# Row copies in block order in a layer-normalising two-layer kernel, with GpSimd's preparation held back

## The chip, the cores and the metric

The kernel runs on one core of a Trainium2 chip. The metric is device time in microseconds (us), the median of several runs. The engines are TensorE (PE in the profile, its weight loads PEld), VectorE (DVE), ScalarE (ACT), GpSimd (POOL) and SyncE (SP, which only issues DMAs here).

## What is computed

Eight batches of 128 token rows and 512 text rows, each row 1024 wide, go through the same two layers. `h` is the row matrix, the layer norms have no learned scale.

```python
h = _L0_tok_ref(log_dt, x, B, inv_A_real, A_imag, 1024)             # S4D kernel, 8 x 128 rows
h = concatenate([h, _L0_txt_ref(char_codebook, x_txt)], axis=1)     # + 8 x 512 rows of trigram codes
h = h + _L0_attn_ref(_layernorm(h), weight, mask)                   # 1024 x 1024, block-masked
h = h + _L0_ffn_ref(_layernorm(h), base_packed, scales, w_ortho)    # 1024 x 1024, dequantised
```

The text rows are a decayed running sum (`DECAY` = 0.95) of trigrams of code words. The token rows come from complex exponentials of the parameters.

## The kernel before

**Tiles.** The 5120 rows are worked in 40 tiles of 128 rows. A tile has number `i = 4 g + j`: `g` is 0 to 7 for the text batches and 8 and 9 for the token rows, `j` is 0 to 3. Every matrix product is three matmuls of 16-bit parts (high by high, high by low, low by high), so one tile is 48 matmuls of 512 columns for layer 1 (L412 to L414) and 48 for layer 2 (L429 to L431).

**Start.** Before the first full tile the weights are built. DVE masks the eight row blocks of w1 (L965) between steps of the text encoding (L862, L877, L886, L893), ACT squares and centres them, PE turns them, ACT and DVE split them in two parts (L633, L843). Then the same is done for w2, with the first two tiles interleaved.

**The rows of a tile.** The encoded columns are turned by the DMA into `h_rows`, in eight blocks `a` of 128 features `b`: feature number `8 b + a` lies at block `a`, place `b`. `rows_high` on ACT (L641) scales the high part into `hrow[j]` in the order of the features, so it writes without gaps and reads with a step of one block row (512 bytes). `rows_low` on DVE (L1034) adds the low part, read with the same step, and sums the row. `std(0, ..)` on ACT (L649) squares the rows into `z`, which is only a place to put the squares. After five small operations (L993 to L1002) `residual` on DVE (L1044), once for each half of 512 features, adds the scaled layer-1 product out of `psA` to `hrow[j]`. `std(1, ..)`, `normalised` (L727, into `z`), its 16-bit high part (L731) and `z_low` (L1026) give the input of layer 2, which the DMA turns. `finish` (L1021) adds layer 2, and the row tile is stored from `hrow[j]`.

**Order.** Each engine runs its own queue in program order and the waits are written out by hand. `whole` lays out the tiles: batch 0 written out, a loop over batches 1 to 5, and batches 6 to 9 written out. In the text tiles two slots of encoding on ACT and DVE stand ahead of `rows_high` and `rows_low`; in the tiles of the last part nothing does.

**GpSimd.** It prepares the token rows. A first part (from L1272 to L1293, which signals `base_ready`) starts once the parameters are there (`tok_taken`). A second part waits for all of w2 (`w_lo[1]`, L1296), needs two sines from ACT (L754, L755, in tile 1) and a reciprocal from DVE (L1141, in tile 1), and then makes eight groups of heads. `group_of` says in which tile PE multiplies a group (L449); ACT copies it out and DVE takes its maximum in the same tile.

Of the kernel before, what the change touches and what calls it, by code (L numbers as in the profile page):

```python
# [26 lines left out]
P = 128  # L27
# [19 lines left out]
def fusion_kernel(nc, x, x_txt, log_dt, B, inv_A_real, A_imag, codebook, weight, mask,  # L47
                  packed, scales, ortho, out):
    CH, H, N, _ = x.shape
    NB, T = x_txt.shape  # L50
# [15 lines left out]
    with ExitStack() as ctx:  # L66
# [176 lines left out]
        def group_of(g, j):  # L243

            if not isinstance(g, int):
                return g - 1 if j == 3 else None
            return {(NB - 2, 1): NB - 3, (NB - 2, 3): NB - 2, (NB - 1, 1): NB - 1}.get((g, j))

        def whole(eng, tile):

            for j in range(TILES):
                tile(0, j)
            with eng.Fori(1, NB - 2) as g:
                for j in range(TILES):
                    tile(g, j)
            for g in range(NB - 2, NBT):
                for j in range(TILES):
                    tile(g, j)
# [346 lines left out]
        def _(act):  # L605
# [30 lines left out]
            def rows_high(g, q, j, i, col):  # L636

                for half in range(2):
                    act.wait_ge(h_turned[half], 32 * (q + 1))
                after(act, stored[j], 16 * g)  # L640
                act.activation(hrow[j].rearrange("p (b a) -> p b a", a=KT),  # L641
                               h_rows[0][:, :, j % 2, :].rearrange("p a b -> p b a"), ACT.Identity,
                               scale=rowscale[:, col:col + 1]).then_inc(hhi_ready, 1)

            def std(l, i, j):

                act.wait_ge(mean_of_rows[l], i + 1)
                after(act, zlo_ready, i)
                act.activation(z[:, :], hrow[j][:, :], ACT.Square, bias=row_mean[l][:, 0:1],  # L649
                               accum_out=row_var[l][:, 0:1]).then_inc(var_ready[l], 1)  # L650
                act.wait_ge(var_ready[l], i + 1)
                act.activation(ln[l][:, 5:6], row_var[l][:, 0:1], ACT.Sqrt, bias=eps[:, :], scale=1.0 / D)\
                    .then_inc(std_ready[l], 1)
# [43 lines left out]
            def tile(g, j):  # L697
# [49 lines left out]
                std(1 if tile00 else 0, i, j)  # L747
# [3 lines left out]
                if tile01:  # L751

                    act.wait_ge(base_ready, 1)
                    act.activation(zr, tmp[0], ACT.Sin)  # L754
                    act.activation(zi, tmp[0], ACT.Sin, scale=0.5).then_inc(sines, 1)  # L755
# [39 lines left out]
                if not tile01:  # L795
                    if not ahead:
                        slot_in(3)
                    slot_out(3)
                if next_span(g, j) is not None:
                    for e in (-2, -1):  # L800
                        keep_chars(next_span(g, j), e)
# [5 lines left out]
        def _(dve):  # L807
# [221 lines left out]
            def rows_low(j, i, col):  # L1029

                dve.wait_ge(hhi_ready, i + 1)
                rows = hrow[j].rearrange("p (b a) -> p b a", a=KT)
                low_rows = h_rows[1][:, :, j % 2, :].rearrange("p a b -> p b a")
                dve.scalar_tensor_tensor(out=rows, in0=low_rows, scalar=rowscale[:, col:col + 1],  # L1034
# [3 lines left out]
            def residual(i, j, h):  # L1038
# [4 lines left out]
                part = hrow[j][:, h * HD:(h + 1) * HD]  # L1043
                dve.scalar_tensor_tensor(out=part, in0=psA[:, h, :], scalar=ln[0][:, 4:5], in1=part,  # L1044
# [52 lines left out]
            def tile(g, j):  # L1097
# [15 lines left out]
                slot_in(0)  # L1113
                if first and j == 1:
# [22 lines left out]
                if first and j == 1:  # L1137
                    residual(i, j, 1)

                    dve.wait_ge(base_ready, 1)  # L1140
                    dve.reciprocal(norm[:, :], norm[:, :]).then_inc(norm_ready, 1)  # L1141
# [69 lines left out]
        def _(pool):  # L1211
# [60 lines left out]
            pool.wait_ge(tok_taken, 3)  # L1272
            flat = ein[:, :, :].rearrange("p a b -> p (a b)")
# [22 lines left out]
            pool.wait_ge(w_lo[1], 2 * KT)  # L1296
# [120 lines left out]
```

## Time and profile before

| What | us |
|---|---|
| Runs shown | 1001.98, 999.97, 996.75 |
| Median of these | 999.97 |
| The profiled execution | 997.17 |
| Its span, first to last instruction | 995.5 |

| Engine | Busy us | Share |
|---|---|---|
| PE | 917.0 | 92% |
| DVE | 728.7 | 73% |
| ACT | 478.6 | 48% |
| POOL | 381.0 | 38% |

The page's line of 40 slices (25 us each) shows PE at 9 tenths or more from the seventh slice to the last but one. The first six read 3, 2, 8, 4, 6, 8. So the time divides into a start, in which PE is often idle, and a long rest in which it is not. A matmul's own duration overlaps its neighbour's, so busy time of PE is read from its sum and not from count times mean.

### The profile page before, as it was taken

What the parts mean: (1) busy time and instruction counts of PE and PEld (TensorE: products, weight loads), DVE (VectorE), ACT (ScalarE), POOL (GpSimd) and SP (SyncE); (2) the same over time, 40 slices, a digit from 0 to 9 for tenths busy, and PEclk for the clock granted to TensorE, in tenths of its full rate; (3) what the DMA queues carried; (4) which work ended last, traced back from release to release, by engine and by line L of the source; (5) the groups of instructions that cost most, each with busy time, mean ns of one, the idle gap of its engine ahead of it and who ended that gap; (6) DMA issues with size and microseconds to landing.
All of it is one profiled execution on the core that took longest, in us unless ns stands there. A gap on an engine that the chain in (4) does not pass through costs nothing.

```text
span 995.5 us, 14416 instructions
## 1 busy us (share of the span) xinstructions
PE 917.0 (92%) x4434; PEld 453.2 (46%) x4434; DVE 728.7 (73%) x1549; ACT 478.6 (48%) x780; POOL 381.0 (38%) x492
## 2 busy tenths in 40 slices
PE   3284689999999999999999999999999999999997
PEld 2152444444544454454445445454545444444443
DVE  7978989888788778778876887797888445445342
ACT  3685554454444444454444454444544545545431
POOL 3860069995390076019205800859592000000000
PEclk9997699999999999999999999999999999999999
DMA  8841132423224341422243332333222352224412
GB/s 273 271 142 32 23 70 53 80 64 70 69 66 88 83 90 43 88 63 68 63 93 69 81 84 68 70 64 70 64 64 64 66 126 64 64 64 78 112 43 64
DMA packets 184554, 81.47 MB, mean 82 GB/s; under 512 B 171840, under 2 KB 175040, under 8 KB 184512
## 3 DMA queue, kind: packets, MB, share of 16 engines
q1 hardware_dynamic: 184512, 80.94, 34.0%
q8 instruction: 22, 0.36, 0.1%
q14 instruction: 20, 0.16, 0.1%
HBM read 18.00 MB, written 20.97 MB: 39 GB/s over the span
## 4 chain that ended last, share of the span: by engine, by line
PE 64%; DVE 20%; ACT 8%; issue 5%; DMA 1%; SPq 1%; DVEq 0%; ACTq 0%
PE psA L412 10%; PE psA L414 10%; PE psA L413 10%; PE psB L431 10%; PE psB L429 10%; PE psB L430 10%; DVE hrow L1034 3%; ACT z L649 3%; PE psT L449 3%; DVE s_lo L893 2%; DVE s L886 2%; ACT hrow L641 2%; DVE prod L877 1%; PE psG L404 1%; DVE prod L862 1%
## 5 line engine op out<-in xcount | busy, mean ns | idle before, releaser
L412 PE MATMUL psA<-w_hi,s_hi 128*128 128x512 f16 x640 | 243.1, 380 | 3.1 <-DVE w_lo L843 3.1
L413 PE MATMUL psA<-w_lo,s_hi 128*128 128x512 f16 x640 | 243.1, 380 | 0.0
L414 PE MATMUL psA<-w_hi,s_lo 128*128 128x512 f16 x640 | 243.1, 380 | 0.0
L429 PE MATMUL psB<-w_hi,z_hi 128*128 128x512 f16 x624 | 237.3, 380 | 2.0 <-DVE w_lo L843 1.9
L430 PE MATMUL psB<-w_lo,z_hi 128*128 128x512 f16 x624 | 237.5, 381 | 0.0
L431 PE MATMUL psB<-w_hi,z_lo 128*128 128x512 f16 x624 | 237.3, 380 | 0.0
L649 ACT ACTIVATE z<-hrow,row_mean 128x1024 f32<-128x1024 f32 x80 | 92.1, 1151 | 206.1 <-DVE row_mean L1014 109.7
L618 ACT ACTIVATE s_hi<-s 128x256 f16<-128x256 f32 x160 | 66.1, 413 | 120.4 <-DVE s L886 118.9
L1034 DVE SCALAR_TENSOR_TENSOR hrow<-h_rows_lo,rowscale,hrow 128x1024 f32<-128x1024 f16 x40 | 89.6, 2239 | 31.7 <-ACT hrow L641 31.4
L893 DVE TENSOR_TENSOR s_lo<-s,s_hi 128x256 f16<-128x256 f32 x160 | 98.7, 620 | 16.2 <-ACT s_hi L618 16.0
L1363 POOL TENSOR_TENSOR zg<-zp,ones 128x80 f32<-128x80 f32 x16 | 8.4, 525 | 254.9 <-PE psT L449 254.8
L641 ACT ACTIVATE hrow<-h_rows_hi,rowscale 128x1024 f32<-128x1024 f16 x40 | 83.2, 2080 | 29.8 <-DMA h_rows_lo<-s_lo 24.0
L414 PEld LDWEIGHTS psA<-w_hi,s_lo 128*128 128x128 f16 x640 | 62.8, 98 | 75.8 <-issue 0.6
L412 PEld LDWEIGHTS psA<-w_hi,s_hi 128*128 128x128 f16 x640 | 62.9, 98 | 75.2 <-DVE w_lo L843 4.8
L431 PEld LDWEIGHTS psB<-w_hi,z_lo 128*128 128x128 f16 x624 | 61.2, 98 | 74.1 <-issue 0.8
L1021 DVE SCALAR_TENSOR_TENSOR hrow<-psB,ws,hrow 128x512 f32<-128x512 f32 x80 | 59.1, 739 | 48.6 <-PE psB L431 48.6
L429 PEld LDWEIGHTS psB<-w_hi,z_hi 128*128 128x128 f16 x624 | 61.2, 98 | 71.7 <-DVE w_lo L843 4.5
L413 PEld LDWEIGHTS psA<-w_lo,s_hi 128*128 128x128 f16 x640 | 62.8, 98 | 67.6 <-issue 0.6
L877 DVE SCALAR_TENSOR_TENSOR prod<-prod,cs,psG 128x256 f32<-128x256 f32 x128 | 61.3, 479 | 42.9 <-ACT chars L613 27.9
L430 PEld LDWEIGHTS psB<-w_lo,z_hi 128*128 128x128 f16 x624 | 61.2, 98 | 64.5
L613 ACT ACTIVATE chars<-psG 128x256 f32<-128x256 f32 x128 | 46.3, 375 | 77.0 <-PE psG L404 76.6
L404 PE MATMUL psG<-hot,cb 128*128 128x258 f16 x160 | 43.7, 290 | 36.4 <-issue 15.0
(205 smaller groups left out, 1245.3 us busy)
## 6 DMA issues: line engine op xcount, KB each, us to landing
out<-hrow SPq DMA_DIRECT2D x39, 512.0 KB, 3.0
tok<-in_L_attn_weight SPq DMA_DIRECT2D x8, 512.0 KB, 6.6
tok<-in_L_ffn_w_ortho SPq DMA_DIRECT2D x6, 512.0 KB, 4.2
w_hi<-in_L_ffn_base_packed SPq DMA_DIRECT2D x1, 2048.0 KB, 10.7
s<-in_L_attn_mask SPq DMA_DIRECT2D x3, 512.0 KB, 6.3
z_parts<-in_L_attn_mask SPq DMA_DIRECT2D x3, 512.0 KB, 6.4
idx<-in_x_txt SPq DMA_DIRECT2D x8, 129.0 KB, 3.2
idx<-in_x_txt SPq DMA_DIRECT2D x8, 128.0 KB, 3.5
```

The lines of the kernel that those rows point to most:

```text
L412: pe.matmul(psA[:, h, :], hi, wh, start=(k == 0), stop=False)
L413: pe.matmul(psA[:, h, :], hi, wl, start=False, stop=False)
L414: mm = pe.matmul(psA[:, h, :], lo, wh, start=False, stop=(k == KT - 1))
L429: pe.matmul(psB[:, h, :], z_cols[0][:, k, :], wh, start=(k == 0), stop=False)
L430: pe.matmul(psB[:, h, :], z_cols[0][:, k, :], wl, start=False, stop=False)
L431: mm = pe.matmul(psB[:, h, :], z_cols[1][:, k, :], wh, start=False, stop=(k == KT - 1))
L618: act.activation(s_hi[par][:, d, :], columns(par, d), ACT.Copy).then_inc(hi_ready, 1)
L641: act.activation(hrow[j].rearrange("p (b a) -> p b a", a=KT), h_rows[0][:, :, j % 2, :].rearrange("p a b -> p b a"), ACT.Identity, scale=r ...
L649: act.activation(z[:, :], hrow[j][:, :], ACT.Square, bias=row_mean[l][:, 0:1], accum_out=row_var[l][:, 0:1]).then_inc(var_ready[l], 1)
L877: dve.scalar_tensor_tensor(out=prod[:, :], in0=prod[:, :], scalar=cs[:, 9:10], in1=psG[:, d % 2, 2:CW + 2], op0=ALU.add, op1=ALU.mult)\
L893: dve.tensor_tensor(s_lo[par][:, d, :], columns(par, d), s_hi[par][:, d, :], ALU.subtract)\
L1034: dve.scalar_tensor_tensor(out=rows, in0=low_rows, scalar=rowscale[:, col:col + 1], in1=rows, op0=ALU.mult, op1=ALU.add, accum_out=row_sum ...
```

## The change

Six edits, all on the order and the buffers of work; no operation is added or taken out.

- `rows_high` and `rows_low` write into `z` in block order, so they read and write without gaps.
- `std(0, ..)` reads `z` and puts its squares into `hrow[j]`.
- `residual` reads the rows from `z` with a step of 128 elements (512 bytes) and writes `hrow[j]` in the order of the features.
- `rows_high` now waits until `z_low` of the tile before has read `z` (`zlo_ready`); the wait for the store of `hrow[j]` moves to `std(0, ..)`.
- All of GpSimd's preparation waits for w2. The reciprocal moves from tile 1 to tile 4 (behind its first encoding slot on DVE), the two sines from tile 1 to the end of tile 4 on ACT.
- The groups 0 to 2 are multiplied one batch later, and `whole` writes out batches 0, 1 and 5 to 9 and loops over 2 to 4.

```diff
         def group_of(g, j):
             if not isinstance(g, int):
-                return g - 1 if j == 3 else None
-            return {(NB - 2, 1): NB - 3, (NB - 2, 3): NB - 2, (NB - 1, 1): NB - 1}.get((g, j))
+                return g - 2 if j == 3 else None
+            return {(NB - 3, 1): NB - 5, (NB - 3, 3): NB - 4, (NB - 2, 1): NB - 3, (NB - 2, 3): NB - 2,
+                    (NB - 1, 1): NB - 1}.get((g, j))
         def whole(eng, tile):
-            for j in range(TILES):
-                tile(0, j)
-            with eng.Fori(1, NB - 2) as g:
+            for g in range(2):
                 for j in range(TILES):
                     tile(g, j)
-            for g in range(NB - 2, NBT):
+            with eng.Fori(2, NB - 3) as g:
+                for j in range(TILES):
+                    tile(g, j)
+            for g in range(NB - 3, NBT):
...
-                after(act, stored[j], 16 * g)
-                act.activation(hrow[j].rearrange("p (b a) -> p b a", a=KT),
-                               h_rows[0][:, :, j % 2, :].rearrange("p a b -> p b a"), ACT.Identity,
+                after(act, zlo_ready, i)
+                act.activation(z.rearrange("p (a b) -> p a b", a=KT), h_rows[0][:, :, j % 2, :], ACT.Identity,
                                scale=rowscale[:, col:col + 1]).then_inc(hhi_ready, 1)
-            def std(l, i, j):
+            def std(l, i, j, g=0):
                 act.wait_ge(mean_of_rows[l], i + 1)
-                after(act, zlo_ready, i)
-                act.activation(z[:, :], hrow[j][:, :], ACT.Square, bias=row_mean[l][:, 0:1],
+                if l == 0:
+                    after(act, stored[j], 16 * g)
+                rows, squared = (z[:, :], hrow[j][:, :]) if l == 0 else (hrow[j][:, :], z[:, :])
+                act.activation(squared, rows, ACT.Square, bias=row_mean[l][:, 0:1],
...
-                if tile01:
-                    act.wait_ge(base_ready, 1)
-                    act.activation(zr, tmp[0], ACT.Sin)
-                    act.activation(zi, tmp[0], ACT.Sin, scale=0.5).then_inc(sines, 1)
...
+                if isinstance(g, int) and (g, j) == (1, 0):
+                    act.wait_ge(base_ready, 1)
+                    act.activation(zr, tmp[0], ACT.Sin)
+                    act.activation(zi, tmp[0], ACT.Sin, scale=0.5).then_inc(sines, 1)
...
                 dve.wait_ge(hhi_ready, i + 1)
-                rows = hrow[j].rearrange("p (b a) -> p b a", a=KT)
-                low_rows = h_rows[1][:, :, j % 2, :].rearrange("p a b -> p b a")
-                dve.scalar_tensor_tensor(out=rows, in0=low_rows, scalar=rowscale[:, col:col + 1],
+                rows = z.rearrange("p (a b) -> p a b", a=KT)
+                dve.scalar_tensor_tensor(out=rows, in0=h_rows[1][:, :, j % 2, :], scalar=rowscale[:, col:col + 1],
                                          in1=rows, op0=ALU.mult, op1=ALU.add,
                                          accum_out=row_sum[0][:, 0:1]).then_inc(hrow_ready, 1)
...
-                part = hrow[j][:, h * HD:(h + 1) * HD]
-                dve.scalar_tensor_tensor(out=part, in0=psA[:, h, :], scalar=ln[0][:, 4:5], in1=part,
+                part = hrow[j][:, h * HD:(h + 1) * HD].rearrange("p (b a) -> p b a", a=KT)
+                rows = z.rearrange("p (a b) -> p b a", a=KT)[:, h * (P // 2):(h + 1) * (P // 2), :]
+                dve.scalar_tensor_tensor(out=part, in0=psA[:, h, :].rearrange("p (b a) -> p b a", a=KT),
+                                         scalar=ln[0][:, 4:5], in1=rows,
                                          op0=ALU.mult, op1=ALU.add, accum_out=row_sum[1][:, h:h + 1])\
...
                 slot_in(0)
+                if isinstance(g, int) and (g, j) == (1, 0):
+                    dve.wait_ge(base_ready, 1)
+                    dve.reciprocal(norm[:, :], norm[:, :]).then_inc(norm_ready, 1)
...
                     residual(i, j, 1)
-                    dve.wait_ge(base_ready, 1)
-                    dve.reciprocal(norm[:, :], norm[:, :]).then_inc(norm_ready, 1)
...
             pool.wait_ge(tok_taken, 3)
+            pool.wait_ge(w_lo[1], 2 * KT)
             flat = ein[:, :, :].rearrange("p a b -> p (a b)")
...
-            pool.wait_ge(w_lo[1], 2 * KT)
             exp(tmp[5], tmp[3], tmp[1], tmp[2], tmp[4])
```

## Rows read from the trace of the kernel before

**Rows 1.** The page: the span, and the busy time of each engine.

```profile
span 995.5 us, 14416 instructions
PE 917.0 (92%) x4434; PEld 453.2 (46%) x4434; DVE 728.7 (73%) x1549; ACT 478.6 (48%) x780; POOL 381.0 (38%) x492
```

**Rows 2.** Busy time by stretch: length, then PE, PEld, DVE, ACT, POOL, clock, DMA.

```profile
16.70:49.80 33.10, 8.54 (x35) 5.89 (x34) 33.06 (x67) 22.12 (x38) 26.94 (x45) 1.00 0.86 305
...
102.50:131.70 29.20, 22.47 (x112) 13.86 (x111) 27.18 (x51) 16.18 (x27) 0.04 (x1) 0.75 0.15 23
...
157.50:180.50 23.00, 20.46 (x95) 9.24 (x95) 21.30 (x41) 9.63 (x16) 21.52 (x19) 1.00 0.30 69
...
303.00:349.30 46.30, 45.85 (x219) 21.70 (x218) 36.06 (x83) 22.90 (x37) 0.00 (x0) 1.00 0.30 71
```

**Rows 3.** Waits of PE: in total, times, longest, in us.

```profile
PE psG L404 <- DVE prod L877: 4.6, 6, 2.0
...
PE psB L429 <- DMA U<-z_parts: 1.7, 1, 1.7
```

**Rows 4.** Time line of DVE at the start: beginning, us, line, operation, tiles.

```profile
17.82 0.68 DVE L886 TENSOR_TENSOR_SCAN s<-decay,prod 128x256 f32<-128x256 f32 x1
...
35.51 0.68 DVE L886 TENSOR_TENSOR_SCAN s<-decay,prod 128x256 f32<-128x256 f32 x1
...
43.88 0.68 DVE L886 TENSOR_TENSOR_SCAN s<-decay,prod 128x256 f32<-128x256 f32 x1
44.48 1.20 DVE L965 SCALAR_TENSOR_TENSOR tok<-tok,bmask 128x1024 f32<-128x1024 f32 x1
...
47.06 1.10 DVE L886 TENSOR_TENSOR_SCAN s<-decay,prod 128x256 f32<-128x256 f32 x1
48.08 1.67 DVE L965 SCALAR_TENSOR_TENSOR tok<-tok,bmask 128x1024 f32<-128x1024 f32 x1
...
62.20 2.04 DVE L1034 SCALAR_TENSOR_TENSOR hrow<-h_rows_lo,rowscale,hrow 128x1024 f32<-128x1024 f16 x1
...
102.52 1.98 DVE L1034 SCALAR_TENSOR_TENSOR hrow<-h_rows_lo,rowscale,hrow 128x1024 f32<-128x1024 f16 x1
...
108.75 0.55 DVE L1141 RECIPROCAL norm<-norm 128x64 f32<-128x64 f32 x1
```

**Rows 5.** Groups by form over the whole span: busy, mean ns of one, idle before.

```profile
L649 ACT ACTIVATE z<-hrow,row_mean 128x1024 f32<-128x1024 f32 x80 | 92.1, 1151 | 206.1 <-DVE row_mean L1014 109.7 <-DVE row_mean L1010 96.4
...
L641 ACT ACTIVATE hrow<-h_rows_hi,rowscale 128x1024 f32<-128x1024 f16 x40 | 83.2, 2080 | 29.8 <-DMA h_rows_lo<-s_lo 24.0 <-issue 5.7
...
L1044 DVE SCALAR_TENSOR_TENSOR hrow<-psA,ln,hrow 128x512 f32<-128x512 f32 x80 | 57.8, 749 | 19.6 <-PE psA L414 16.3 <-DVE ln L1002 0.2
```

**Rows 6.** Time line of ACT: the first sine and the reload of the square root.

```profile
107.62 0.74 ACT L754 ACTIVATE zp<-U 128x640 f32<-128x640 f32 x1
...
132.20 1.28 ACT L652 ACT_TABLE_LOAD   x1
```

**Rows 7.** Time line of POOL: first part, first and last; second part, first; group 0, last.

```profile
19.15 0.62 POOL L1249 TENSOR_SCALAR ein<-ein 128x128 f32<-128x128 f32 x1 [14.54 <-ACT C L668]
...
65.61 0.32 POOL L1293 TENSOR_TENSOR norm<-norm,U 128x64 f32<-128x64 f32 x1
...
131.66 0.72 POOL L1249 TENSOR_SCALAR Yb<-Yb 128x640 f32<-128x640 f32 x1 [65.73 <-DVE w_lo L843]
...
138.69 2.66 POOL L1250 TENSOR_SCALAR Yb<-U 128x640 f32<-128x640 f32 x1
...
236.36 1.32 POOL L1387 COPY Yb<-Y 64x1024 f32<-64x1024 f32 x1
```

**Rows 8.** Time line of PE: its wait at the end of tile 3.

```profile
180.53 0.41 PE L404 MATMUL psG<-hot,cb 128*128 128x258 f16 x2 [2.02 <-DVE prod L877]
```

**Rows 9.** Busy time in the 6 us behind that, columns as in Rows 2.

```profile
180.00:186.00 6.00, 5.47 (x19) 2.37 (x20) 4.40 (x8) 2.40 (x6) 5.12 (x12) 0.72 0.24 46
```

**Rows 10.** Time line of DVE, tile 4: the last of its first encoding slot.

```profile
186.58 0.82 DVE L886 TENSOR_TENSOR_SCAN s<-decay,s,prod 128x256 f32<-128x256 f32 x1 [0.23 <-DVE prod L877]
```

More of the change, by code:

```diff
@@ L745, in tile @@
                     slot_out(0)
-                std(1 if tile00 else 0, i, j)
+                std(1 if tile00 else 0, i, j, g)
                 if tile00:
```

## The prediction

> **What bounds the kernel now.** I read the page first: PE is busy 917 of 995.5 us [rows 1]. Then the busy time by stretch. In a stretch of the loop PE is busy 45.85 of 46.30 us while DVE has 36.06 and ACT 22.90 [rows 2]: there PE is the bound, and a shorter copy of rows on ACT or DVE can give back at most the 0.45 us that PE is idle. The start is the opposite. In the masking of w1 DVE is busy 33.06 of 33.10 us and PE 8.54; in the building of w2 DVE has 27.18 of 29.20 and PE 22.47 [rows 2]. The chain of waits runs through DVE there, so what DVE loses or saves counts in full. Last I read the waits of PE. After the start they are few: six waits for an encoding product of DVE, the longest 2.0 us, and one of 1.7 us for the last turned rows [rows 3]. The longest one stands at the end of tile 3 [rows 8]. The granted clock is 0.72 in the 6 us behind it [rows 9]; a part of them ran at the lower of the two levels (1.2 against 2.4 GHz), which cost (1 - 0.72) x 6 = 1.7 us more. That wait is worth 3.7 us. So the change can win in two places only: the start, and the first tiles behind it.
>
> **GpSimd held back, at the start.** POOL now works from 19.15 to 65.93 us, beside the masking and the building of w1 [rows 7]. DVE's scan begins a step at 17.82, 35.51, 43.88 and 47.06 [rows 4]. The first four steps take 17.69 us, the next two 8.37, that is 4.42 and 4.19 each; four steps at the second pace would take 0.95 less. In the last step the scan takes 1.10 in place of 0.68 and the mask 1.67 in place of 1.20 [rows 4], 0.89 together. With POOL silent I take back 0.95 + 0.89 = 1.84 us. The bounds are 0.9 (only the last step, if something else sets the pace of the others) and 2.4 (some of it again in the building of w1).
>
> **The copies without gaps.** Nothing in the trace reads the two parts without gaps into `z`; the nearest row is the mask on DVE, two sources in SBUF, 1024 elements, no gaps: 1.20 [rows 4]. `rows_low` has 2.04 and 1.98 in tiles 0 and 1 [rows 4]. The copy so loses 0.84 and 0.78. On ACT 2.080 becomes about 1.151, the square of the same size [rows 5]; at the start that isn't on the path, since DVE arrives later, and it counts nothing. In tile 0 the 0.84 is on the path, as ACT's square waits for the row's mean and the rest of w1's split stands behind it.
>
> **The residual with a step.** Its 512 elements now come from SBUF with the step that the copies had. The step costs 0.78 for 1024 elements in `rows_low`, so 0.39 for 512, twice per tile. It can cost nothing, if the product out of PSUM sets the pace of its 0.749 us [rows 5], and at most another 0.75, if it doubles the whole. I take 0.39, as the same step was read in the copies. Per tile DVE so saves nothing: -0.78 + 0.78. In tile 1 both are on the path to PE's turning of w2, and I count 0 (bounds -0.8 and +0.7). In tile 0 the residual lies beside ACT's squares, which are later, and its 0.39 is hidden. In the full tiles the residual has to be done before PE comes back to the same half of `psA`, most of a tile later; hidden. In tile 39 the second residual is on the path: PE's wait of 1.7 for the last rows [rows 3] grows by 0.4.
>
> **Reciprocal and sines.** The reciprocal leaves tile 1, where DVE is the bound: -0.5, from its 0.55 with the overlap of the next instruction [rows 4]. The sines leave tile 1 too. They stand on ACT ahead of w2's split, which waits for DVE, so they themselves count nothing; but they make ACT load the square root again, 1.28 us at 132.20 [rows 6], between the second norm of tile 1 and the instruction for which PE waits. -1.28.
>
> In tile 4 the same work comes back: two loads and two sines, 2 x 1.28 + 2 x 0.74 = 4.0 us of ACT. Queued behind them are the code words and the square root of tile 5, and DVE's products wait for those. ACT is half idle there [rows 2], so I count it at 0 by itself and put it into the wait of tile 5 below. The reciprocal in tile 4 waits for `base_ready`, and all of DVE's tile stands behind it. The first part takes 65.93 - 19.15 = 46.8 us and would start at 131.66 less what the start has won by then (1.84 + 0.84 + 0.5 = 3.2), so it ends at 175.3. DVE comes there at 187.40 [rows 10] less 4.5 and less the 3.7 of tile 3: 179.2. It is clear by 3.9 us. The groups are not late either: group 0 is ready at 237.7 now [rows 7], later by 46.8 that is 281, and it is wanted a batch (some 90 us) later than now.
>
> **The first full tiles.** With POOL's second part DVE has 21.30 us of work in the 23.0 of tile 3; at the share of the quiet loop (36.06 of 46.30) it would be 17.9 [rows 2]. The stretch is 3.4 us per tile. The first part cost 1.84 us over the 33 us of the masking, some 1.2 per tile. Now the first part lies beside tiles 2 and 3, DVE is earlier by about 2 x 2.2 = 4.4 us at the end of tile 3, and the 2.02 us of wait and the 1.7 of the clock go. What is late next is tile 5, the next odd tile: the second part now lies beside tiles 4 and 5, with the sines. DVE comes into it without the delay from the start. I take half of the old loss there, 1.9, and so a gain of 3.7 - 1.9 = 1.8; the bounds are 3.7 (no wait) and 0 (the whole wait again).
>
> **Waits and queues that move.** `rows_high` waits for `z_low` of the tile before. In the text tiles it stands behind an encoding slot whose scan DVE makes after that `z_low`, so the wait is over when ACT comes to it. In the last tiles no slot stands ahead, and it waits about a microsecond on an engine that is half idle, while the copy itself is 0.93 shorter: 0. The store's wait moves later in the tile: 0. SP issues nothing in another order. The loop has three rounds in place of five; PE's 0.45 us of idle time in a half round [rows 2] allows at most 0.5 for that, and I count none.
>
> **Sum.** Start: 1.84 + 0.84 + 0 + 0.5 + 1.28 = 4.5. Tiles 3 and 5: 1.8. Last tile: -0.4. Together -5.9 us. The profiled execution took 997.17 (span 995.5 and 1.7 around it), so 991.3 on that footing. The runs before differ by 5.2 among themselves, and their median of 999.97 is 2.8 above the profiled one; against the median the forecast is 994.1.
>
> **Rivals.**
> - The wait comes back whole in tile 5. For it: the stretch of 3.4 a tile is the same, and ACT's 4.0 us are new. Against it: DVE starts without a delay. Gain 4.5 - 0.4 = 4.1, time 995.9; with a microsecond or two more from the sines 997 to 998.
> - The wait vanishes. For it: DVE no longer waits for the longer copy on ACT in the quiet tiles. Gain 4.5 + 3.7 - 0.4 = 7.8, time 992.2, and 991 with the bounds of the start.
> - The change doesn't do what it says: the copies cost the same without gaps, the residual costs more. Then tile 0 wins nothing and tile 1 loses 0.8: 4.5 - 0.84 - 1.56 + 1.8 - 0.4 = 3.5, time 996.5.
> - Slower: DVE is blocked for whole instructions of POOL in tiles 4 and 5. The second part's instructions last up to 2.66 us [rows 7], and a tile has ten DVE instructions with two sources in SBUF (four scans, four low parts, `rows_low`, `z_low`). If each waited half of such an instruction, the stretch would be 13.3 us a tile in place of 3.4. Over the 38 us of this part, 1.7 tiles, that is 22.6; DVE's idle time (10.2 in two tiles, 8.7 in 1.7) takes a part, and 13.9 are left for PE, 15.6 with the clock. Against the gain of 7.8 the kernel would be 7.8 slower, 1007.8. It decides from a stretch of some 9 a tile. Against it stands that the same instructions stretched tile 3 by 3.4 only.
>
> By the Trainium skill, page SBUF — State Buffer, section SBUF: two separate sides, a GpSimd instruction and a DVE instruction with two SBUF inputs exclude each other, and the loser blocks for the whole instruction of the other. The trace agrees in kind: the scan goes from 0.68 to 1.10 beside POOL [rows 4], and the residual, with one source in PSUM, stays at a mean of 749 ns over all 80 [rows 5]. Taken by the letter for each meeting this rule gives the last rival.
>
> **How the numbers follow.** The forecast (994.1) has 0.45, the whole wait 0.28, no wait 0.15, copies not quicker 0.05, slower 0.07. Half a per cent is 5.0 us, about what a measurement of this kernel can tell from no change. The forecast stands 0.9 beyond that, so about two thirds of its chance count as faster, all of the third case and little of the second: faster 0.50, same 0.43, slower 0.07. The range goes from 987 (no wait, upper bounds of the start, and the 2.8 by which runs differ from the median) to 1000 (the whole wait with the sines, and the same 2).
>
> **What would show it.** In the profile after: steps of 4.19 us in the masking throughout; L1034's successor near 1.2 and the copy on ACT near 1.15; L1044's near 1.14; no table load between the norms of tile 1; no wait of 2 us at the end of tile 3, and PE's first full tile 4.5 us earlier. The forecast is wrong if the wait of PE in tile 5 is 2 us or more with a lower clock behind it, or if DVE waits for `base_ready` in tile 4.

## The result and the profile after

| | Before | After |
|---|---|---|
| Median, us | 998.93 (4 runs) | 984.89 (4 runs, 983.74 to 985.48) |
| Ratio, 95% interval | | 0.9856, 0.9841 to 0.9872 |
| The profiled execution | 997.17 | 983.74 |
| Its span | 995.5 | 982.0 |

The kernel is faster by 14.0 us, or 1.4%, of which 13.5 us show between the two profiled executions. The forecast was 994.1 with a range from 987 to 1000, so the time lies below the range.

The page of the changed kernel, its span and its engines, against [rows 1]:

```profile
span 982.0 us, 14053 instructions
PE 913.5 (93%) x4434; PEld 453.1 (46%) x4434; DVE 717.2 (73%) x1549; ACT 445.1 (45%) x780; POOL 368.7 (38%) x492
```

DVE has 11.5 us less work and ACT 33.5 less, and PE the same number of instructions. The busy times don't say where the 13.5 us of span went. The groups by form of the changed kernel answer to [rows 5] (busy us, mean ns of one, idle before):

```profile
L1047 DVE SCALAR_TENSOR_TENSOR hrow<-psA,ln,z 128x512 f32<-128x512 f32 x80 | 85.9, 1100 | 23.2 <-PE psA L416 20.8
L1036 DVE SCALAR_TENSOR_TENSOR z<-h_rows_lo,rowscale,z 128x1024 f32<-128x1024 f16 x40 | 64.7, 1616 | 19.8 <-ACT z L643 19.7
L652 ACT ACTIVATE hrow<-z,row_mean 128x1024 f32<-128x1024 f32 x40 | 46.0, 1149 | 65.9 <-DVE row_mean L1013 65.9
...
L643 ACT ACTIVATE z<-h_rows_hi,rowscale 128x1024 f32<-128x1024 f16 x40 | 45.7, 1143 | 36.1 <-DMA h_rows_lo<-s_lo 32.5 <-DVE z_parts L1029 3.5
```

ACT's copy takes 1.143 in place of 2.080, the residual 1.100 in place of 0.749, and DVE's copy has a mean of 1.616 with 1.27 where GpSimd is silent (the 61.10 row below).

To place the gain I cut the span at three points: the first mask of w1 on DVE, the first layer-1 matmul of tile 2, and that of tile 6. DVE's time line of the kernel before (beginning, us, instruction) at the first of these, at the integer pass over w1, and at two points in the loop that are needed below:

```profile
18.41 1.20 DVE L965 SCALAR_TENSOR_TENSOR tok<-tok,bmask 128x1024 f32<-128x1024 f32 x1
...
58.38 2.58 DVE L1057 TENSOR_SCALAR w_hi<-w_hi 128x4096 int32<-128x4096 int32 x1
...
361.75 1.21 DVE L1197 TENSOR_REDUCE kmax<-tok  x1
...
404.22 0.35 DVE L852 TENSOR_SCALAR hot<-idx,pidf 128x256 f16<-128x256 int32 x1
```

PE's time line of the kernel before at the starts of tiles 2 and 6, and the two gaps of one batch in the loop:

```profile
135.56 0.38 PE L412 MATMUL psA<-w_hi,s_hi 128*128 128x512 f16 x1
...
227.34 0.38 PE L412 MATMUL psA<-w_hi,s_hi 128*128 128x512 f16 x1
...
300.49 0.31 PE L404 MATMUL psG<-hot,cb 128*128 128x258 f16 x1 [0.43 <-issue]
...
315.71 0.33 PE L404 MATMUL psG<-hot,cb 128*128 128x258 f16 x1 [0.45 <-DVE prod L877]
```

DVE's time line of the changed kernel, with the points of [rows 4] and the reciprocal:

```profile
17.36 1.22 DVE L902 TENSOR_REDUCE mred<-z_parts 128x32 f32<-128x1024 int32 x1 [0.92 <-DMA z_parts<-in_L_attn_mask]
18.49 0.68 DVE L889 TENSOR_TENSOR_SCAN s<-decay,prod 128x256 f32<-128x256 f32 x1
19.09 1.20 DVE L968 SCALAR_TENSOR_TENSOR tok<-tok,bmask 128x1024 f32<-128x1024 f32 x1
...
46.60 0.69 DVE L889 TENSOR_TENSOR_SCAN s<-decay,prod 128x256 f32<-128x256 f32 x1
47.21 1.20 DVE L968 SCALAR_TENSOR_TENSOR tok<-tok,bmask 128x1024 f32<-128x1024 f32 x1
...
57.59 2.28 DVE L1061 TENSOR_SCALAR w_hi<-w_hi 128x4096 int32<-128x4096 int32 x1
...
61.10 1.27 DVE L1036 SCALAR_TENSOR_TENSOR z<-h_rows_lo,rowscale,z 128x1024 f32<-128x1024 f16 x1
...
100.64 1.28 DVE L1036 SCALAR_TENSOR_TENSOR z<-h_rows_lo,rowscale,z 128x1024 f32<-128x1024 f16 x1
...
179.26 0.52 DVE L1121 RECIPROCAL norm<-norm 128x64 f32<-128x64 f32 x1
...
348.10 1.21 DVE L1202 TENSOR_REDUCE kmax<-tok  x1
...
389.91 0.35 DVE L855 TENSOR_SCALAR hot<-idx,pidf 128x256 f16<-128x256 int32 x1
```

PE's time line of the changed kernel, with every kind of gap that is left behind the start:

```profile
131.86 0.38 PE L414 MATMUL psA<-w_hi,s_hi 128*128 128x512 f16 x1
...
217.20 0.30 PE L406 MATMUL psG<-hot,cb 128*128 128x258 f16 x1 [0.69 <-DVE prod L880]
...
218.75 0.38 PE L414 MATMUL psA<-w_hi,s_hi 128*128 128x512 f16 x1
...
391.31 0.44 PE L406 MATMUL psG<-hot,cb 128*128 128x258 f16 x2 [0.18 <-DVE prod L880]
...
968.12 0.38 PE L431 MATMUL psB<-w_hi,U 128*128 128x512 f16 x1 [2.14 <-DMA U<-z_parts]
```

The first column of the table that follows depends on when a load lands. The block mask's words come by DMA, and DVE waits 0.92 us for them here. The first mask stands at 18.4 to 22.2 in the executions of this study. All that comes behind it is shifted with it. So I compare the stretches behind it and not the spans. Each row is one profiled execution.

| Profiled execution | First mask at | To tile 2 | Tiles 2 to 5 | Tile 6 to the end | Span |
|---|---|---|---|---|---|
| before | 18.41 | 117.15 | 91.78 | 768.16 | 995.5 |
| after | 19.09 | 112.77 | 86.89 | 763.25 | 982.0 |
| rows only | 20.95 | 118.10 | 89.32 | 764.13 | 992.5 |
| hold only | 19.47 | 113.60 | 89.55 | 767.18 | 989.8 |
| copy twice | 19.57 | 112.13 | 89.89 | 766.31 | 987.9 |
| residual without step | 21.75 | 112.55 | 86.89 | 762.91 | 984.1 |
| low copy with step | 22.17 | 114.81 | 89.39 | 769.03 | 995.4 |
| first part early | 20.76 | 116.43 | 87.25 | 765.36 | 989.8 |
| root first | 18.48 | 111.77 | 86.90 | 763.25 | 980.4 |
| root behind the sines | 21.21 | 111.95 | 89.22 | 764.52 | 986.9 |
| root in tile 5 | 19.49 | 112.03 | 85.98 | 765.50 | 983.0 |
| after, again | 21.39 | 112.62 | 86.95 | 763.24 | 984.2 |

Between before and after the four parts are +0.68, -4.38, -4.89 and -4.91, together -13.5. The two executions of the changed kernel agree within 0.15 in each stretch behind the mask.

Two things have to be known to read the table. First, the way from the last mask to the copy of tile 0 took 13.2 to 14.4 us in the nine executions with GpSimd held, so differences of half a us in the second column can be scatter. Secondly, the last column of "copy twice" and of "root in tile 5" holds 1.7 us that belong to the very end: behind its wait for the last rows PE ran there at a mean granted clock of 0.89, in both, and at 1.00 in the changed kernel. The stretch from that wait to the end, in the run with the copy twice and in the changed kernel (columns as in [rows 2]):

```profile
972.30:987.89 15.59, 12.21 (x48) 5.03 (x48) 1.50 (x2) 0.00 (x0) 0.00 (x0) 0.89 0.16 60
...
968.10:982.00 13.90, 10.52 (x48) 4.62 (x48) 1.50 (x2) 0.00 (x0) 0.00 (x0) 1.00 0.17 66
```

Up to tile 28 a tile without any wait of PE takes 21.27 us, and 24.84 with a group of the token rows. In the loop of the kernel before, tiles 9, 13, 17 and 21 (`j` = 1, each two tiles behind one with a group) took 22.53 to 22.57, from two gaps as at 300.49 and 315.71. After the change tile 9 takes 21.27, tiles 13 and 17 take 21.67, and tile 21, which has a group now, 24.87. The busy time by stretch, columns as in [rows 2]: the masking, tile 3, a stretch of the loop, and tile 5.

```profile
17.36:49.20 31.84, 8.20 (x32) 5.54 (x31) 31.42 (x68) 22.55 (x37) 0.00 (x0) 1.00 0.88 314
...
154.05:175.32 21.27, 21.27 (x104) 10.06 (x102) 17.21 (x37) 9.31 (x17) 19.86 (x18) 1.00 0.32 74
301.00:346.00 45.00, 45.00 (x230) 23.26 (x229) 32.02 (x77) 20.96 (x38) 5.30 (x18) 1.00 0.36 74
196.59:218.75 22.16, 21.47 (x104) 9.99 (x102) 18.62 (x40) 13.51 (x22) 20.51 (x21) 1.00 0.31 72
```

PE has no idle time left in tile 3 nor in the loop stretch, although POOL works in tile 3 for 19.86 of 21.27 us. Tile 5 keeps a gap of 0.69.

### The profile page after: what moved, and what is told of

It reads as the page before. It is cut to its first block, busy times and chain, and to the rows that moved or that the text cites. A ratio compares the mean times of both kernels' runs of the same rounds, so it can differ in the third digit from the quotient of the medians.

```text
span 982.0 us, 14053 instructions
## 1 busy us (share of the span) xinstructions
PE 913.5 (93%) x4434; PEld 453.1 (46%) x4434; DVE 717.2 (73%) x1549; ACT 445.1 (45%) x780; POOL 368.7 (38%) x492
## 4 chain that ended last, share of the span: by engine, by line
PE 72%; DVE 15%; ACT 5%; issue 4%; DMA 2%; SPq 1%; DVEq 0%; ACTq 0%
PE psA L415 11%; PE psA L414 11%; PE psA L416 11%; PE psB L431 11%; PE psB L433 11%; PE psB L432 11%; PE psT L451 3%; DVE s L889 2%; DVE z L1036 2%; PE psG L406 1%; DVE hrow L1047 1%; DVE prod L880 1%; DVE w_lo L846 1%; ACT hrow L652 1%; DVE prod L865 1%
## 5 line engine op out<-in xcount | busy, mean ns | idle before, releaser
L652 ACT ACTIVATE z<-hrow,row_mean 128x1024 f32<-128x1024 f32 x40 | 45.9, 1148 | 137.7 <-DVE row_mean L1017 137.7
L896 DVE TENSOR_TENSOR s_lo<-s,s_hi 128x256 f16<-128x256 f32 x160 | 92.8, 583 | 15.5 <-ACT s_hi L620 15.4
L1047 DVE SCALAR_TENSOR_TENSOR hrow<-psA,ln,z 128x512 f32<-128x512 f32 x80 | 85.9, 1100 | 23.2 <-PE psA L416 20.8
L1368 POOL TENSOR_TENSOR zg<-zp,ones 128x80 f32<-128x80 f32 x16 | 6.1, 381 | 208.7 <-PE psT L451 208.6
L1036 DVE SCALAR_TENSOR_TENSOR z<-h_rows_lo,rowscale,z 128x1024 f32<-128x1024 f16 x40 | 64.7, 1616 | 19.8 <-ACT z L643 19.7
L652 ACT ACTIVATE hrow<-z,row_mean 128x1024 f32<-128x1024 f32 x40 | 46.0, 1149 | 65.9 <-DVE row_mean L1013 65.9
```

The source lines that it names most:

```text
L652: act.activation(squared, rows, ACT.Square, bias=row_mean[l][:, 0:1], accum_out=row_var[l][:, 0:1]).then_inc(var_ready[l], 1)
L896: dve.tensor_tensor(s_lo[par][:, d, :], columns(par, d), s_hi[par][:, d, :], ALU.subtract)\
L1036: dve.scalar_tensor_tensor(out=rows, in0=h_rows[1][:, :, j % 2, :], scalar=rowscale[:, col:col + 1], in1=rows, op0=ALU.mult, op1=ALU.add, ...
L1047: dve.scalar_tensor_tensor(out=part, in0=psA[:, h, :].rearrange("p (b a) -> p b a", a=KT), scalar=ln[0][:, 4:5], in1=rows, op0=ALU.mult, o ...
```

## The experiments

**Theories.** The loop's part was the one that I had not forecast. The first theory gave it to the copies of the rows, above all ACT's: DVE waits for that copy, and these waits fell from 31.4 to 19.7 us. The rival gave it to the groups that come a batch later and to the batches written out. The two halves of the change separate them.

**The rows alone**, on the kernel before:

```diff
+  rows_high, rows_low: into z in block order;  std(0, ..): z into hrow
+  residual: reads z with the step of 128 elements
   whole, group_of, the sines, the reciprocal, GpSimd's waits: as before
```

> The kernel before with the row copies into z, the squares into hrow and the residual with a step; GpSimd, the sines, the reciprocal, the groups and the written-out batches stay as before. Theory (the time in the loop is won by the shorter copies): PE's idle time of 0.88 us in each second tile goes, about -5.2 us over tiles 6 to 39; at the start only the first copy counts, -0.8; of the wait at the end of tile 3 a part goes, -1 to -2; last tile +0.3. Together -6 to -8 us against before. Rival (the loop's time is won by the groups a batch later and the batches written out): the loop stays, -0.8, -1 and +0.3, together -1 to -2 us.

Measured: 994.11, 4.4 less than the kernel before (998.52 beside it), ratio 0.9949 (0.9931 to 0.9968). From tile 6 on -4.03, tiles 2 to 5 -2.46, both as the theory has them. The start is +0.95 where -0.8 was expected. Most of the reason stands in one line. With GpSimd's first part beside it, the integer pass over w1's high part took 3.67 us here, against 2.58 in the kernel before and 2.28 above (57.59), where POOL is silent:

```profile
61.44 3.67 DVE L1059 TENSOR_SCALAR w_hi<-w_hi 128x4096 int32<-128x4096 int32 x1
```

GpSimd's time line beside the pass, in the kernel before and then in this one:

```profile
58.90 3.46 POOL L1253 TENSOR_TENSOR U<-U 128x640 f32<-128x640 f32 x1
...
61.41 1.54 POOL L1255 TENSOR_TENSOR U<-U 128x640 f32<-128x640 f32 x1
```

In the kernel before DVE's pass began first (58.38), and GpSimd's instruction took 3.46. Here GpSimd's began first, by 0.03 us, took 1.54, and DVE's pass was the long one. So part of what GpSimd costs at the start was a matter of which of the two came first.

**The hold alone**, on the changed kernel:

```diff
-  act.activation(z.rearrange("p (a b) -> p a b", a=KT), h_rows[0][:, :, j % 2, :], ...
+  act.activation(hrow[j].rearrange("p (b a) -> p b a", a=KT),
+                 h_rows[0][:, :, j % 2, :].rearrange("p a b -> p b a"), ...
   (rows_low, std and residual as before too)
```

> The changed kernel with the row copies and the residual of before (with a step into hrow). GpSimd held, sines, reciprocal and groups moved, batches written out as in the change. Theory: the start keeps what GpSimd's hold, the reciprocal and the sines give, -1.8, -0.5 and -1.3, so about -3; tiles 2 to 5 up to -4; the loop keeps its idle time of 0.88 us in each second tile, 0. Together -5 to -8 us against before. Rival (the loop's time is won by groups and written-out batches): a further -5 in the loop, together -11 to -13 us.

Measured: 993.65, 4.9 less than before, ratio 0.9951 (0.9935 to 0.9967). The start keeps -3.55, tiles 2 to 5 -2.23, and from tile 6 on there is -0.98. So the loop belongs to the rows for about four fifths. In both stretches behind the start the two halves nearly add up to the whole: -2.46 and -2.23 against -4.89, -4.03 and -0.98 against -4.91. Tile by tile they don't. The hold alone takes the lateness of tile 9 whole (22.56 to 21.27) and 0.77 at tile 21, with the long copies still in place, and it adds 1.05 at tile 7. The rows alone also take 0.69 at tile 9 and 0.93 at tile 21. Nor do the halves add up at the start (+0.95 and -3.55 against -4.38). Inside tiles 2 to 5 the hold alone did not remove the long wait, it moved it to tile 5 (24.78 us), as PE's time line of this kernel shows:

```profile
221.08 0.31 PE L406 MATMUL psG<-hot,cb 128*128 128x258 f16 x1 [3.31 <-DVE prod L879]
```

**ACT's copy twice**, on the changed kernel:

```diff
+                act.activation(z..., h_rows[0]..., ...).then_inc(twice, 1)
+                act.wait_ge(twice, i + 1)
                 act.activation(z..., h_rows[0]..., ...).then_inc(hhi_ready, 1)
```

> The changed kernel with ACT's copy of the high rows made twice, one behind the other, so that the pair takes about 2.3 us, as one copy took before; DVE's own work is unchanged. Theory (the loop was won because DVE no longer waits for ACT's copy): the gaps of PE in each second tile come back, +4 to +6 us against the changed kernel, and DVE's wait for ACT's copy grows from 7 to some 30 us. Rival (the loop was won by DVE's own shorter copy, or by the groups): 0 to +1 us.

Measured: 990.73, +5.8 on the changed kernel, of which +3.00 in tiles 2 to 5 (tile 5 again with the full 3.31) and +3.06 from tile 6 on. Of these 3.06, 1.69 is the lower clock at the very end, as shown under the table. From the start of tile 6 to that of tile 39 the time is 727.81, against 726.36 in the changed kernel and 731.59 before. So of 5.2 us in the loop only 1.45 came back, far short of the theory's +4 to +6. DVE's wait for ACT's copy is 48.9 us (19.7 in the changed kernel, where the expectation has 7). PE's time line, tiles 5 and 13:

```profile
220.04 0.42 PE L407 MATMUL psG<-hot,cb 128*128 128x258 f16 x2 [3.31 <-DVE prod L884]
...
394.66 0.33 PE L407 MATMUL psG<-hot,cb 128*128 128x258 f16 x1 [0.64 <-DVE prod L884]
```

**DVE's copy with a step**, ACT's left short:

```diff
-                rows = z.rearrange("p (a b) -> p a b", a=KT)
+                rows = z.rearrange("p (a b) -> p b a", a=KT)
+                low_rows = h_rows[1][:, :, j % 2, :].rearrange("p a b -> p b a")
```

> The changed kernel with DVE's copy of the low rows going through the same places with a step of 512 bytes; ACT's copy and the residual stay as they are. The copy takes at least the 2.0 us of before. Theory (the loop was won mainly by ACT's copy): the DVE copy has the rest, +1 to +2 us in tiles 6 to 39, and +0.8 in tile 0 on the way to w2; together +2 to +4 us, with DVE's wait for ACT's copy staying under 25 us in all. Rival (DVE's own time is what counts): +5 us or more in tiles 6 to 39.

Measured: 996.92, ratio 0.9974 (0.9963 to 0.9985). From tile 6 on it is +5.78 on the changed kernel: the rival's number. The gaps of the kernel before are back, one of them more than doubled, although ACT's copy is as short as it was made. DVE's copy in tile 0, and then PE's time line at the two gaps of one batch:

```profile
64.66 2.09 DVE L1037 SCALAR_TENSOR_TENSOR z<-h_rows_lo,rowscale,z 128x1024 f32<-128x1024 f16 x1
```

PE, tile 13:

```profile
385.60 0.30 PE L406 MATMUL psG<-hot,cb 128*128 128x258 f16 x1 [0.40 <-issue]
...
401.47 0.33 PE L406 MATMUL psG<-hot,cb 128*128 128x258 f16 x1 [1.10 <-DVE prod L880]
```

The first theory falls as I put it. It is not above all ACT's copy; DVE's own time counts for more (+5.9 from tile 6 to tile 39, against +1.45 for ACT's copy made twice).

**The residual without its step**:

```diff
-                rows = z.rearrange("p (a b) -> p b a", a=KT)[:, h * (P // 2):(h + 1) * (P // 2), :]
+                rows = z[:, h * HD:(h + 1) * HD].rearrange("p (b a) -> p b a", a=KT)
```

> The changed kernel with the residual reading the rows from z without a step; this takes the rows in block order where the order of the features is wanted, so it leaves the reordering out. The residual falls from 1.10 to about 0.75 us, DVE does 0.7 us less per tile, 28 us in all. Theory (hidden in the full tiles): tile 1 -0.7 (two residuals on the path to w2), last tile -0.35, the rest 0: -1.0 us against the changed kernel. Rival (DVE's busy time counts in the loop as well): a further 0.35 per tile or more, -10 us.

Measured: 985.91, ratio 0.987 (0.9852 to 0.9889), no difference that can be told from the changed kernel. The residual has 0.75 again and DVE 21.0 us less work (696.2). Nothing of the rival's -10 came, and of the theory's -1.0 the stretches show -0.56. This small sum hides larger parts. From w2's scale to tile 2 it is -0.63 and in the last wait -0.43, both near the theory's -0.7 and -0.35. Tiles 13 and 17 each lose their 0.40. Against that, the way to the copy of tile 0 is 0.40 longer, and tile 7 takes 22.22, 0.95 more, with a gap of 0.76.

**What these runs say together.** Behind a group of the token rows DVE takes its maximum, and GpSimd works on the next group beside it, from 353.06 to 390.17 in the kernel before. Two instructions of DVE there, with the one of GpSimd that overlaps the second:

```profile
371.39 2.99 DVE L1034 SCALAR_TENSOR_TENSOR hrow<-h_rows_lo,rowscale,hrow 128x1024 f32<-128x1024 f16 x1 [0.42 <-ACT hrow L641]
...
385.61 3.38 POOL L1386 TENSOR_TENSOR Yb<-Y,ones 64x1024 f32<-64x1024 f32 x1
...
386.70 2.56 DVE L893 TENSOR_TENSOR s_lo<-s,s_hi 128x256 f16<-128x256 f32 x1
```

A tile later, with GpSimd silent, the same two take 1.99 and 0.42. After the change they take 2.85 and 2.57 in this place, so this cost stays. That it is there helps to explain why only the tiles soon behind a group are late: tile 9 has no group ahead of it in the kernel with the hold alone, and it is on time with the long copies. How much of the lateness is GpSimd's work and how much the group's own was not taken apart.

In this stretch DVE hardly has a wait for PE until the one-hot codes at the end of the next `j` = 1 tile. PE's gather waits for these codes and, as the last thing (L877), for an encoding product that stands two instructions behind them. I take the stretch at the group of tile 11 (from the `kmax` row to the `hot` row, shown above for before and after) and put the length of tile 13 beside it.

| Execution | DVE, `kmax` to `hot` | Tile 13 | over 21.27 |
|---|---|---|---|
| before | 42.47 | 22.53 | 1.26 |
| hold only | 42.51 | 22.55 | 1.28 |
| copy twice | 42.23 | 22.19 | 0.92 |
| low copy with step | 43.24 | 23.18 | 1.91 |
| after | 41.81 | 21.67 | 0.40 |
| rows only | 41.79 | 21.67 | 0.40 |
| residual without step | 41.10 | 21.27 | 0 |

PE loses what the stretch has above some 41.3 us (41.81 - 0.40, 42.47 - 1.26 = 41.2, 43.24 - 1.91), whichever instruction or wait it is made of, and below that nothing. That is why 1.5 us of longer copies cost all of their time there, and why the 1.4 us of shorter residuals could win 0.4 per batch at most. Sorted by kind, the stretch went from 42.47 to 41.81 like this: DVE's copies -0.87, its residuals +1.40, its waits -0.51 (for ACT's copy -0.42 and for code words -0.50, for the deviation +0.24, for PE +0.18), and instructions that meet GpSimd -0.69 (a low part from 1.11 to 0.41, one scan +0.50, two scans -0.49). DVE's own work for the rows so grew by 0.53. The gain came from waits and meetings behind it. This is a reading of two traces; no run moved these meetings by themselves.

**GpSimd's first part early again**, the rest as changed:

```diff
             pool.wait_ge(tok_taken, 3)
-            pool.wait_ge(w_lo[1], 2 * KT)
 ...
+            pool.wait_ge(w_lo[1], 2 * KT)
             exp(tmp[5], tmp[3], tmp[1], tmp[2], tmp[4])
```

> The changed kernel with GpSimd's first part started as early as before, beside the masking of w1; the second part, sines, reciprocal and groups stay where the change puts them. Theory: the masking takes 29.7 us in place of 28.1 from the first to the last mask, the last mask 0.5 more, and the integer pass over w1's high part 0.3 to 1.4 more; +2.3 to +3.4 us at the start; tiles 2 and 3 stay at about 22.2 and 21.3. Rival (holding GpSimd was worth its time only in tiles 2 to 5): 0 to +0.5 at the start.

Measured: 991.44, ratio 0.9925 (0.9903 to 0.9946). To tile 2 it is +3.66 on the changed kernel: 1.53 from the first to the last mask (29.65 against 28.12), 0.47 in the last mask, 1.22 in the integer pass, and 0.44 in small waits. With the other edits in place the hold is worth this at the start, more than the 1.84 of the forecast. Here too an instruction of GpSimd began ahead of the integer pass (61.22 against 61.41), as in the run with the rows alone and unlike the kernel before. Tiles 2 to 5 have +0.36, and tile 7 comes out at 23.34 with a gap of 1.87: the late place has moved on by one odd tile. DVE's time line at the last mask and the integer pass:

```profile
50.41 1.67 DVE L968 SCALAR_TENSOR_TENSOR tok<-tok,bmask 128x1024 f32<-128x1024 f32 x1
...
61.41 3.50 DVE L1061 TENSOR_SCALAR w_hi<-w_hi 128x4096 int32<-128x4096 int32 x1
```

**Three places for a square root**, to move table loads of ACT off the path. The time line of ACT in the changed kernel shows the load in question at the start:

```profile
63.80 1.15 ACT L652 ACTIVATE hrow<-z,row_mean 128x1024 f32<-128x1024 f32 x1 [0.15 <-DVE row_mean L1013]
...
65.06 1.28 ACT L655 ACT_TABLE_LOAD   x1
66.36 0.29 ACT L655 ACTIVATE ln<-row_var,eps 128x1 f32<-128x1 f32 x1
```

```diff
             act.sem_inc(tok_ready, 2)
+            act.wait_ge(consts, 6)
+            act.activation(ln[0][:, 6:7], eps[:, :], ACT.Sqrt)
```

> The changed kernel with one square root of one column made by ACT at its very beginning, so that its table is there before tile 0. In the trace of the changed kernel ACT loads that table (1.28 us at 65.06) between the squares of tile 0 and the row's deviation, for which DVE waits. Theory: the load goes into ACT's idle time at the beginning, -1.3 us in the time from the first copy of tile 0 to the first full tile, and so in all. Rival (another engine is as late there): 0 to -0.4 us.

Measured: 984.47, ratio 0.9854 (0.9833 to 0.9874). From the first copy of tile 0 to w2's scale it is 38.02 against 39.16, -1.14, near the load's 1.28. To tile 2 -1.00. In the medians that is lost in the scatter (984.89 and 984.81 for the changed kernel).

```diff
                     act.activation(zi, tmp[0], ACT.Sin, scale=0.5).then_inc(sines, 1)
+                    act.activation(ln[1][:, 6:7], eps[:, :], ACT.Sqrt)
```

> The same, and a second such square root right behind the two sines of tile 4, so that the table of the square root comes back before tile 5 needs it (1.28 us at 207.37 in the changed kernel). Theory: the one late tile that is left, tile 5, falls from 22.16 to about 21.3 us, -0.9, with the start -2.2 us in all. Rival (tile 5 is late from GpSimd's work beside DVE, not from the table): tile 5 stays at 22.2, -1.3 us in all.

Measured: 986.70, ratio 0.988 (0.9857 to 0.9902). Both expectations of tile 5 fell: it takes 24.50. The code words of the next slot stand behind the load on ACT, so DVE waits 1.85 for them in place of 0.34, and then it meets GpSimd three times: scan 2.05 (0.86), DVE's copy 2.49 (1.67), low part 1.28 (0.41), the values in brackets from the run with the root first alone. DVE's time line in tile 5 with the root behind the sines:

```profile
202.88 0.48 DVE L883 SCALAR_TENSOR_TENSOR prod<-prod,cs,psG 128x256 f32<-128x256 f32 x1 [1.85 <-ACT chars L615]
203.40 2.05 DVE L892 TENSOR_TENSOR_SCAN s<-decay,s,prod 128x256 f32<-128x256 f32 x1
...
208.32 2.49 DVE L1039 SCALAR_TENSOR_TENSOR z<-h_rows_lo,rowscale,z 128x1024 f32<-128x1024 f16 x1
...
210.93 1.28 DVE L899 TENSOR_TENSOR s_lo<-s,s_hi 128x256 f16<-128x256 f32 x1
```

```diff
                     rows_high(g, q, j, i, col)
+                if isinstance(g, int) and (g, j) == (1, 1):
+                    act.activation(ln[1][:, 6:7], eps[:, :], ACT.Sqrt)
```

> The changed kernel with the square root at ACT's beginning, as in the run that had only that, and a second one in tile 5 right behind ACT's copy of the high rows, where ACT is idle for some 0.9 us and no code words stand behind it. Theory (DVE's late arrival in tile 5 comes from the 2.2 us that it waits there for the deviation, 1.3 of it the table load): tile 5 falls from 22.18 to 21.3 us, with the start's -1.1 it is -2.0 us against the changed kernel. Rival (whatever moves DVE against GpSimd there brings new collisions): tile 5 stays at 22 or above, as it did with the square root right behind the sines (24.5 us).

> The changed kernel once more, beside the next one on the same chip, so that the two are compared under the same conditions. Every theory expects about 985 us, with the first mask of w1 between 18 and 22 us, as its load lands, and every stretch behind it as in its first profile: 112.8 us from there to the first full tile, 86.9 for tiles 2 to 5.

Measured side by side: 984.81 for the changed kernel and 985.81 (ratio to the kernel before 0.9874, 0.9853 to 0.9895) for the root in tile 5. Tile 5 falls to 21.27 as expected, tile 7 takes 21.81 where it had 21.27, together -0.4. The rest went at the end: PE ran at a lower granted clock behind its wait for the last rows, so that the stretch from there to the end took 15.59 in place of 13.90, 1.7 us more. In the 6.9 us beginning 0.7 us behind that wait the clock was 0.79 (columns as in [rows 2]):

```profile
968.10:975.00 6.90, 6.90 (x27) 2.82 (x26) 0.51 (x1) 0.00 (x0) 0.00 (x0) 0.79 0.04 13
```

None of the three is measurably better than the changed kernel.

## Why the prediction was wrong, and where it was right

Term by term, forecast and then measured: the start 4.5 and 4.38; tiles 2 to 5 1.8 and 4.89; the loop and the tiles up to the last 0 and 5.23; the last rows -0.4 and -0.37. The first mask, 0.68 later, was no term of the sum. Two terms failed. Neither of the two signs by which the forecast was to be wrong came (a wait of 2 us in tile 5, a wait for `base_ready`), as both looked at tiles 4 and 5 and none at the loop.

**Failed: the loop.** The step was "a shorter copy of rows on ACT or DVE can give back at most the 0.45 us that PE is idle", and in the sum it stood at nothing. Three things were wrong in it. The window of [rows 2] began at 303.00, behind the first of the two gaps (300.49), and so it showed one of them. It also held GpSimd silent throughout (0.00), while the late tiles have part of their stretch beside GpSimd's work on a group. A gap also costs more than its idle time: the two idle times make 0.88, the tile was longer by 1.26 to 1.30. And the price was never multiplied. Six tiles of the kernel before were late, four by 1.3, the last two by 0.5 and 0.25, together 5.9 us; after the change 0.7 are left of that. I also set DVE's work per tile at "-0.78 + 0.78" and concluded that nothing was to be had. By the ledger above its work even grew by 0.53 in two tiles, but it began later meetings and waits at other times, and these gave back 1.2 in the trace. The mean shares of 46 us, 36.06 of DVE, did not show that DVE is the bound in the part of them behind a group.

**Failed: the new wait in tile 5.** The step was "I take half of the old loss there, 1.9", a term that was put too high. Tile 5 took 22.31 before and 22.16 after, so there was no new loss at all; its gap of 0.69 stands for one of 0.81. Tiles 3 and 4 gave back 3.17 and 1.32, so the 3.7 that I had for the old wait was a little small too. The rival of the whole wait in tile 5 was not idle: that is what came with the hold alone (3.31 of wait) and with ACT's copy twice (3.31), and 1.94 of it with DVE's copy long. The two shorter copies kept it away. I had worked out this term for the hold alone and the copies' term for the start alone.

**Right in its sum: the start.** It gave 4.38 from the first mask on, against 4.5. From the first to the last mask it gave 1.55, and the last mask itself is shorter by 0.47, 2.02 together (forecast 1.84). The copy in tile 0 gave 0.77 in the time from it to w2's scale (0.84). Tile 1, reciprocal and table load gave 1.83 (33.43 to 31.60; forecast 0 + 0.5 + 1.28). But of the shorter mask little arrived. From the beginning of the last mask to the copy of tile 0 the gain was 0.23, where the mask's 0.47 and the integer pass's 0.30 should have left 0.77. DVE waits 0.70 there for ACT's high part of w1, just ahead of the pass (at 56.92), and has no such wait in the kernel before; in the executions with GpSimd held this wait runs from 0 to 1.2. So the four gains that make 4.38 are 1.55, 0.23, 0.77 and 1.83, and that their sum came so near is in part luck. The integer pass was not in the forecast at all; it has one source, and I had looked at instructions with two. It took 2.58 in the kernel before, where it had begun ahead of GpSimd's instruction; at the 3.50 or 3.67 of the runs in which GpSimd's began first, the hold would have been worth about a us more.

By the Trainium skill, page SBUF — State Buffer, section Who interferes with whom, a one-source `tensor_scalar` of VectorE can take the shared pair of ports as well, and which of the two engines is blocked is decided by the order of issue. The trace agrees with both: the pass has 2.28 with GpSimd silent, 2.58 where it began 0.52 ahead of GpSimd's instruction, and 3.50 and 3.67 where it began 0.19 and 0.03 behind one.

**Right: the rest.** The last tile's wait went from 1.73 [rows 3] to 2.14, the forecast 0.4. DVE came to the reciprocal at 179.26 with no wait (forecast 179.2, clear). ACT's wait for `z_low` ahead of its copy is 3.5 us in all and does not show in PE. DVE was not blocked for whole instructions of GpSimd at each meeting: tile 3 stands at 21.27 with POOL at work in it nearly throughout. In the rival of copies that are not quicker, the words have 0.8 lost in tile 1 and the sum takes 1.56; with 0.8 its time would have been 995.7. The copies were quicker, so this rival fell.

## What to carry over

Before a small idle share is put at nothing, take the lengths of equal pieces of work (tiles, rounds) and look which of them are longer, by how much, and how many there are. A net of zero on an engine that is the bound for part of a round says little: what counts is where each instruction stands against the engine's waits and against what shares its ports. Two halves of a change that act on the same late place are costed there together.

## What was not expected of the hardware

- A step of 512 bytes costs nearly the same for one stepped operand as for three. DVE's copy of 1024 elements took 1.98 to 2.04 with only the 16-bit source stepped [rows 4], 2.04 to 2.09 with both sources and the result stepped, and 1.27 with none. With one source in PSUM the stepped 512 elements took 1.10 against 0.749.
- The lower clock does not follow from the length of a wait of PE. A granted clock of 0.72 stood behind a wait of 2.02 [rows 9] and one of 2.71 (root behind the sines, tile 5), 1.00 behind waits of 3.31 (hold only and copy twice, tile 5) and of 2.14 (after, last tile), and 0.89 from waits of 2.08 (root in tile 5, last tile) and 2.03 (copy twice, last tile) to the end. I had priced it as part of the wait. What decides it stays open.
- The load of the mask's words moves the first mask from 18.4 to 22.2 us between executions. In the two profiled executions of the changed kernel it makes 2.3 us, and their spans differ by 2.2. That it is the greater part of the scatter of each kernel's runs was not tried.
- Which of DVE and GpSimd comes first can decide which of them loses: 2.58 and 3.46 in one order, 3.67 and 1.54 in the other, with the starts 0.03 us apart in the second.
